# Issuing each image's load of the convolution result from GpSimd's software DMA queue in place of SyncE's queue, in a convolution, Fourier-mixing and feed-forward kernel

## The chip, the cores and the metric

The kernel runs on one core of one Trainium2 chip. The metric is device microseconds (us) of that core for one execution of the whole program. In the names below PE is the matrix engine (TensorE), PEld its weight loads, DVE is VectorE, ACT is ScalarE, POOL is GpSimd, and SP is SyncE, which here does nothing but issue DMAs. "SPq", "DVEq" and "POOLq" are the instruction queues (sequencers) of these engines.

## What is computed

The input is x, 32 images of 96 channels and 56 x 56 points (3136 points, called tokens), float32. Two layers follow each other:

```
h = depthwise_conv7x7(x) + conv_b                       # layer 0
h = LN(h)*ln_g + ln_b;  h = gelu(h @ w1 + b1) @ w2 + b2
t = h * layer_scale + x                                 # residual stream, "t1"
a = relu(BN(LN(t) @ aw1.T));  X = fft over the 3136 tokens   # layer 1, mixing
xr = relu(Re X*r - Im X*i + rb);  xi = relu(Im X*r + Re X*i + ib)
t = t + BN(ifft(xr + j*xi).real @ aw2.T)                # "t2"
out = t + qlinear(relu(qlinear(LN(t), fw1)), fw2)       # fp8 feed-forward
```

## The kernel before

**Two phases.** `conv_phase` computes the convolution for all images, four channels at a time, and stores it to a tensor in HBM, `h_dram` (the profile calls it h_tokens): 24 groups of channels x 112 partitions x (32 images x 28 tokens x 4 channels). `image_phase` then goes through the images. An image is 7 chunks of 448 tokens (`NC = 7`).

**A pipeline over three images.** One turn of the loop in `image_phase` (L616) works on three images at once: image n in part 1 (the first MLP and the first half of the Fourier transform), image n-1 in part 2 (the spectrum and the inverse), image n-2 in part 3 (the second residual and the feed-forward), and it also normalises image n+1. The turns are "start", "first", "second", then a loop of 29 "steady" turns (n = 2 to 30), then "last", "after" and "end". The steps within a turn stand in a table of due times (`STAGES`), shifted for each engine by `LATER`; each engine runs its own sorted list in order and waits on semaphores.

**The steps named here.** M1 (L1037) and M2 (L1043) are the two matmuls of the first MLP. A (L1065 on PE, L810 on ACT) is the outer transform, whose seven results SP stores to `outer_spectrum` (L674). B (L1077) is the inner transform, which reads the tile `inner`; SP loads it back from `outer_spectrum` in two parts (L685), after its stores have landed (L680). SP then loads the tile `back` (L702), which AP (L1106) multiplies at the beginning of the next turn. DVE adds to the result of AP the residual `t_old` (L967), which SP fetches from HBM (L637). S2 (L1113) transposes that sum. POOL computes a reciprocal root for each layer norm (L720), sums and differences of the spectrum (L766) and the normalised tile `h_norm` of the next image (L737, steps L0N).

**The load in question.** `h` is one tile, 112 partitions x 24 groups x 28 x 4 float32. One DMA of 24 x 112 runs of 448 bytes (2688 runs, 1176 KB) fills it from `h_dram`. It is issued at the beginning of a turn, when POOL has normalised the last chunk of the image before (semaphore `h_normed`), since the tile has one copy; DVE waits for it (`h_loaded`) at the first step L0S of the turn (L873), in which it takes the statistics of `h`. SP comes to it after the last steps of the turn before: the stores of A, the two loads of `inner`, and the store of the output image (L707). The first load of all, in "start", has only the barrier between the phases ahead of it, and the load of `x_sb` (L633) behind it.

Of the kernel before, what the change touches and what calls it, by code (L numbers as in the profile page):

```python
# [18 lines left out]
NQ = NTOK // PT  # L19
# [10 lines left out]
CC = 4  # L30
# [22 lines left out]
def blocks(g, kind):  # L53

    pairs = min(PAIRS, NS // 2 - PAIRS * g)
    return pairs + (NS % 2 if g == NG - 1 and kind < 2 else 0)
# [29 lines left out]
def before(n, k, per, ring):  # L86

    if k >= ring:
        return n, k - ring
    return n - 1, max(j for j in range(per) if j % ring == k % ring)  # L90
# [370 lines left out]
def image_phase(nc, x_img, h_dram, t1_dram, g_dram, v_dram, wts, out_img):  # L461
# [8 lines left out]
    with ExitStack() as ctx:  # L470
        def sb(name, shape, dt=F32):
            return ctx.enter_context(nc.sbuf_tensor(name, shape, dt))
# [3 lines left out]
        def signal(name, per, unit=1, first=0):  # L476
            signals.append(Signal(ctx, nc, name, per, unit, first))
            return signals[-1]
# [11 lines left out]
        h = sb("h", [PT, NPART, NQ, CC])  # L490
# [28 lines left out]

        passed = ctx.enter_context(nc.semaphore("passed"))  # L520

        h_loaded = signal("h_loaded", 1, 16)
        x_loaded = signal("x_loaded", 1, 16)

        t1_stored = [signal(f"t1_stored{k}", len(range(k, NC, 4)), 16) for k in range(4)]
# [12 lines left out]
        h_normed = signal("h_normed", NC)  # L538
# [73 lines left out]
        def turns(eng, turn):  # L612
            turn("start", -1)
            turn("first", 0)
            turn("second", 1)
            with eng.Fori(2, NB - 1) as n:  # L616
                turn("steady", n)
            turn("last", NB - 1)
            turn("after", NB)
            turn("end", NB + 1)  # L620
# [6 lines left out]
        def _(sp):  # L627
            def turn(kind, n):
                p1, p2, p3 = (kind in k for k in (PART1, PART2, PART3))
                followed = kind in ("start", "first", "second", "steady")  # L630
# [7 lines left out]
                                 t1_dram[bass.ds(turn_ - 2, 1), :, CW * c:CW * c + CW].rearrange("o c t -> (o c) t")  # L638
                                 ).then_inc(t1_fetched[c % 3].sem, 16)

                if followed:

                    sp.wait_ge(h_normed.sem, h_normed.at(n))
                    sp.dma_start(h[:, :, :, :].rearrange("p k q c -> p k (q c)"),
                                 h_dram[:, :, bass.ds((n + 1) * (NQ * CC), NQ * CC)].rearrange("k p f -> p k f")
                                 ).then_inc(h_loaded.sem, 16)
                if kind == "start":
                    load_x()
                for name, c in orders[kind]["sp"]:
# [26 lines left out]
                    if name == "A" and c == NC - 1:  # L676
# [6 lines left out]
                        first = 2 * PAIRS * H2  # L683
# [20 lines left out]
                if p3:  # L704
# [3 lines left out]
                                 ).then_inc(out_stored.sem, 16)  # L708

            turns(sp, turn)  # L710
            sp.wait_ge(out_stored.sem, out_stored.at(NB + 1))

        @block.gpsimd
        def _(pool):
            def deviation(which, c, ready):

                su = sums[which]
                w = su.shape[1]
                at = w * (c % 2)
                nc.gpsimd.tensor_tensor(scales[which][:, at:at + w], su[:, :, 5], minus_half[:, 0:w], ALU.pow  # L720
                                        ).then_inc(ready.sem, 1)

            def turn(kind, n):
                for name, c in orders[kind]["pool"]:
                    if name == "L0S" and c == NC - 1:
                        pool.wait_ge(ln0_seen.sem, ln0_seen.at(n + 1))
                        deviation(0, 0, ln0_ready)
                    if name == "L0N":
                        if c == 0:
                            pool.wait_ge(ln0_ready.sem, ln0_ready.at(n + 1))  # L730

                        b, j = before(n + 1, c, NC, 3)
                        pool.wait_ge(ht_made.sem, ht_made.at(b, j))
                        pool.sem_inc(passed, 1)
                        for j in range(CH):
                            q = CH * c + j
                            last = nc.gpsimd.tensor_scalar(  # L737
                                h_norm[:, c % 3, j, :].rearrange("p (k c) -> p k c", c=CC), h[:, :, q, :],
                                sums[0][:, q, 3:4], scales[0][:, q:q + 1], ALU.add, ALU.mult)
                        last.then_inc(h_normed.sem, 1)  # L740
                    if name == "T":
                        pool.wait_ge(ln1_seen.sem, ln1_seen.at(n, c))

                        pool.wait_ge(act1_done.sem, act1_done.at(*before(n, 2 * c + 1, 2 * NC, 4)))
                        deviation(1, c, ln1_ready)
                    if name == "S2":
                        pool.wait_ge(ln2_seen.sem, ln2_seen.at(n, c))

                        pool.wait_ge(xn2_done.sem, xn2_done.at(*before(n, c, NC, 2)))
                        deviation(2, c, ln2_ready)  # L750
                        pool.wait_ge(ln2_ready.sem, ln2_ready.at(n, c))
                        pool.sem_inc(passed, 1)
                        at = slice(CH * (c % 2), CH * (c % 2) + CH)
                        nc.gpsimd.tensor_tensor(offsets[:, at], scales[2][:, at], sums[2][:, :, 3], ALU.mult  # L754
                                                ).then_inc(ln2_offset.sem, 1)
                    if name == "B":
                        g, kind = c // KINDS, c % KINDS
                        w = blocks(g, kind)

                        pool.wait_ge(mix_made.sem, mix_made.at(*before(n, 2 * g + 1, ND, 4)))  # L760
                        pool.wait_ge(pm_done.sem, pm_done.at(n, c))
                        pool.sem_inc(passed, 1)
                        for k in range(2):
                            def half(t):
                                return t[:, c % 2, k, 0:w * PT // 2].rearrange("p (s k) -> p s k", s=w)
                            last = nc.gpsimd.tensor_tensor(  # L766
                                both[:, g % 2, kind, 0:w, k * PT // 2:(k + 1) * PT // 2], half(plus), half(minus),
                                ALU.subtract if k else ALU.add)
                        last.then_inc(both_done.sem, 1)

            turns(pool, turn)

        @block.scalar
# [630 lines left out]
```

## Time and profile before

| | |
|---|---|
| time, median of 3 runs | 3881.64 us (3880.57 to 3883.92) |
| time of the profiled execution | 3882.75 us |
| its span (first to last instruction) | 3881.0 us |
| granted TensorE clock, mean of the span | 0.98 |
| busy: PE / DVE / ACT / POOL | 95% / 75% / 64% / 44% of the span |
| DMA | 535.27 MB, mean 138 GB/s |

The convolution takes about the first 580 us, and the turns the rest. Busy times are shares of the whole span; a single turn is read from the timeline of its engines. The duration of a DMA instruction on SP is the time that its issue took, not that of the transfer; "to landing" is the time from the issue until its semaphore was raised.

### The profile page before, as it was taken

Reading aid. Unit: us, or ns where it says so; the run is one execution under the profiler, and the core shown is the slowest. Engines: PE = TensorE matmul, PEld = TensorE weight load, DVE = VectorE, ACT = ScalarE, POOL = GpSimd, SP = SyncE. Lnnn points to the kernel's source line nnn. Section 1 sums busy time; section 2 is a strip of 40 time slices with the busy share of each in tenths; the row PEclk is TensorE's granted clock in tenths of the full one; section 3 lists DMA queues with packets and bytes.
Section 4 is the critical chain, followed back from the end, with each engine's and each line's share of the span. In section 5 each row is a group of like instructions: output and inputs, shape, how many; then the busy total and the mean of one; then the engine's idle time right before and its main releaser. Section 6 shows DMA issues by size and latency. Waiting matters only on the chain.

```text
span 3881.0 us, 82989 instructions
## 1 busy us (share of the span) xinstructions
PE 3703.2 (95%) x21010; PEld 2694.6 (69%) x21010; DVE 2904.3 (75%) x9312; ACT 2464.9 (64%) x5250; POOL 1717.8 (44%) x2439
## 2 busy tenths in 40 slices
PE   4999995999999999999999999999999999999986
PEld 2555543777777777777777777777777777777774
DVE  1333333588888888888888888888888888888875
ACT  2444432566767676766677766767767767766765
POOL 1111153555444444444545544444555445554531
PEclk9999997999999999999999999999999999999996
DMA  7677752545444445545555444555555545555432
GB/s 169 170 188 183 193 143 60 137 124 138 137 135 135 135 137 139 138 136 139 137 138 139 137 137 135 138 139 139 138 138 139 139 137 139 138 139 139 127 107 60
DMA packets 402346, 535.27 MB, mean 138 GB/s; under 512 B 218554, under 2 KB 378794, under 8 KB 382762
## 3 DMA queue, kind: packets, MB, share of 16 engines
q1 hardware_dynamic: 387852, 513.23, 48.5%
q10 hardware_dynamic: 14272, 20.04, 2.4%
q14 instruction: 199, 1.62, 0.1%
q8 instruction: 23, 0.38, 0.0%
HBM read 296.64 MB, written 236.50 MB: 137 GB/s over the span
## 4 chain that ended last, share of the span: by engine, by line
PE 64%; issue 8%; POOL 5%; DVE 4%; DMA 2%; ACT 1%; DVEq 0%; POOLq 0%; SPq 0%; ACTq 0%
PE psum L1043 11%; PE psum L1037 10%; PE psum L1077 8%; PE psum L1057 6%; PE psum L1065 5%; POOL h_norm L737 4%; PE psum L1106 4%; PE psum L1088 3%; PE psum L1099 3%; PE psum L1129 3%; PE psum L1113 2%; PE psum L1136 2%; PE psum L1087 2%; PE psum L1086 2%; PE psum L1049 2%
## 5 line engine op out<-in xcount | busy, mean ns | idle before, releaser
L720 POOL TENSOR_TENSOR scales<-sums,minus_half 112x4 f32<-112x4 f32 (+1 forms) x480 | 638.9, 1333 | 915.7 <-DVE sums L890 829.0
L766 POOL TENSOR_TENSOR both<-plus,minus 128x224 f32<-128x224 f32 (+2 forms) x768 | 463.9, 624 | 735.4 <-DVE minus L956 667.0
L1043 PE MATMUL psum<-hid,w_sb 128*96 128x448 f32 x1344 | 542.2, 539 | 0.1
L1037 PE MATMUL psum<-hn,w_sb 96*128 96x448 f32 x1344 | 540.5, 542 | 0.9 <-ACT hn L787 0.8
L414 PE MATMUL c_psum<-c_xt,c_toeplitz 128*112 128x448 f32 x1152 | 459.6, 542 | 20.3 <-ACT c_toeplitz L343 20.3
L802 ACT ACTIVATE hid<-psum,b_sb 128x448 f32<-128x448 f32 x672 | 411.3, 634 | 86.2 <-PE psum L1037 50.3
L451 DVE TENSOR_SCALAR c_h<-c_psum,c_bias 112x448 f32<-112x448 f32 x192 | 199.0, 1037 | 356.7 <-PE c_psum L414 356.7
L737 POOL TENSOR_SCALAR h_norm<-h,sums,scales 112x96 f32<-112x96 f32 x896 | 455.7, 521 | 0.7 <-PE psum L1030 0.3
L820 ACT ACTIVATE uw<-psum,spec 128x224 f32<-128x224 f32 (+2 forms) x768 | 360.0, 523 | 136.9 <-PE psum L1077 134.2
L1077 PEld LDWEIGHTS psum<-inner_dft,inner 112*128 112x128 f32 x2816 | 367.5, 193 | 59.5 <-issue 50.1
L1037 PEld LDWEIGHTS psum<-hn,w_sb 96*128 96x128 f32 x1344 | 251.1, 191 | 197.9 <-issue 170.0
L1077 PE MATMUL psum<-inner_dft,inner 112*128 112x112 f32 x2816 | 379.0, 276 | 1.2 <-DVE minus L956 1.0
L860 ACT CAST h<-psum 128x448 f16<-128x448 f32 x672 | 314.4, 543 | 76.3 <-PE psum L1129 72.3
L1043 PEld LDWEIGHTS psum<-hid,w_sb 128*96 128x96 f32 x1344 | 211.7, 163 | 214.8 <-issue 201.5
L843 ACT ACTIVATE xn<-t_rows,offsets,scales 112x96 fp8e5<-112x96 f32 x896 | 344.5, 459 | 1.8 <-POOL offsets L754 1.8
L940 DVE SCALAR_TENSOR_TENSOR act<-psum,scales,below 112x192 f32<-112x192 f32 x896 | 309.2, 405 | 38.8 <-PE psum L1057 28.8
L956 DVE SCALAR_TENSOR_TENSOR plus<-psum,spec,uw 128x224 f32<-128x224 f32 (+2 forms) x768 | 324.2, 422 | 10.8 <-ACT uw L820 9.6
L414 PEld LDWEIGHTS c_psum<-c_xt,c_toeplitz 128*112 128x112 f32 x1152 | 195.3, 178 | 197.0 <-issue 197.0
L1057 PE MATMUL psum<-aw_sb,t 96*112 96x192 f32 x1792 | 330.4, 327 | 0.5 <-DVE t L918 0.5
L1065 PE MATMUL psum<-act,outer_dft 113*116 113x192 f32 x1792 | 330.0, 327 | 0.0
L956 DVE SCALAR_TENSOR_TENSOR minus<-psum,spec,uw 128x224 f32<-128x224 f32 (+2 forms) x768 | 323.1, 421 | 0.0
L1057 PEld LDWEIGHTS psum<-aw_sb,t 96*112 96x112 f32 x1792 | 285.5, 177 | 26.9 <-issue 25.8
(103 smaller groups left out, 6851.9 us busy)
## 6 DMA issues: line engine op xcount, KB each, us to landing
outer_spectrum<-outer SPq DMA_DIRECT2D x224, 336.0 KB
inner<-outer_spectrum SPq DMA_DIRECT2D x32, 1764.0 KB, 11.2
c_xpad<-x SPq DMA_DIRECT2D x96, 392.0 KB, 10.4
h_tokens<-c_h SPq DMA_DIRECT2D x24, 1568.0 KB, 7.3
h<-h_tokens SPq DMA_DIRECT2D x32, 1176.0 KB, 18.1
x_sb<-x SPq DMA_DIRECT2D x32, 1176.0 KB, 7.5
residual_stream<-t SPq DMA_DIRECT2D x224, 168.0 KB, 2.2
inner_inverse<-unmixed SPq DMA_DIRECT2D x224, 168.0 KB, 2.2
```

The costliest lines, as they stand in the source:

```text
L414: last = pe.matmul(psum[0:PT, 4 + k % 4, 0:NB * NYB], toeplitz[:, c, half, BR * d:BR * (d + 1), :].rearrange("p t x -> p (t x)"), xt[:, sl ...
L720: nc.gpsimd.tensor_tensor(scales[which][:, at:at + w], su[:, :, 5], minus_half[:, 0:w], ALU.pow).then_inc(ready.sem, 1)
L737: last = nc.gpsimd.tensor_scalar(h_norm[:, c % 3, j, :].rearrange("p (k c) -> p k c", c=CC), h[:, :, q, :], sums[0][:, q, 3:4], scales[0][ ...
L766: last = nc.gpsimd.tensor_tensor(both[:, g % 2, kind, 0:w, k * PT // 2:(k + 1) * PT // 2], half(plus), half(minus), ALU.subtract if k else ...
L802: nc.scalar.activation(hid[:, c % 2, m, :], bank("M1", c, m, CW, 128), ACT.Gelu, bias=b1_sb[:, m:m + 1]).then_inc(gelu_done.sem, 1)
L820: last = nc.scalar.activation(uw[:, c % 2, k, 0:w * PT // 2].rearrange("p (s k) -> p s k", s=w), re, ACT.Identity, bias=spec[:, kind, shif ...
L956: last = nc.vector.scalar_tensor_tensor(out=dst[:, c % 2, k, 0:w * PT // 2].rearrange("p (s k) -> p s k", s=w), in0=im, scalar=spec[:, kin ...
L1037: pe.matmul(bank("M1", c, m, CW, 128), w1_sb[:, m * 128:(m + 1) * 128], hn[:, c * CW:(c + 1) * CW], start=True, stop=True).then_inc(m1_mad ...
L1043: last = pe.matmul(dst, w2_sb[:, m, :], hid[:, c % 2, m, :], start=(m == 0), stop=(m == KF - 1))
L1057: last = pe.matmul(dst[:, j * H2:(j + 1) * H2], t1[:, c % 4, at:at + PT], aw1_sb[:, :], start=True, stop=True)
L1065: last = pe.matmul(dst[:, j * H2:(j + 1) * H2], outer_dft[:, CH * c + 2 * m + j, :], act1[:, (2 * c + m) % 4, j, :], start=True, stop=True)
L1077: last = pe.matmul(dst[:, u * PT:(u + 1) * PT], inner[:, at:at + 128], inner_dft[:, :], start=True, stop=True)
```

## The change

The wait and the DMA of `h` leave SP's list and stand, word for word, at the beginning of POOL's list for the same turns. POOL issues DMAs through its own queue, whose descriptors are written by software on that engine; no other DMA of this kernel uses it. The semaphore `h_loaded` is made outside the list of signals that SP raises by one image's worth at the beginning, and its count starts accordingly (`first=1`).

```diff
@@ image_phase
-        h_loaded = signal("h_loaded", 1, 16)
+        h_loaded = Signal(ctx, nc, "h_loaded", 1, 16, first=1)
@@ sync: turn(kind, n)
-                if followed:
-
-                    sp.wait_ge(h_normed.sem, h_normed.at(n))
-                    sp.dma_start(h[:, :, :, :].rearrange("p k q c -> p k (q c)"),
-                                 h_dram[:, :, bass.ds((n + 1) * (NQ * CC), NQ * CC)].rearrange("k p f -> p k f")
-                                 ).then_inc(h_loaded.sem, 16)
@@ gpsimd: turn(kind, n)
+                if kind in ("start", "first", "second", "steady"):
+                    pool.wait_ge(h_normed.sem, h_normed.at(n))
+                    pool.dma_start(h[:, :, :, :].rearrange("p k q c -> p k (q c)"),
+                                   h_dram[:, :, bass.ds((n + 1) * (NQ * CC), NQ * CC)].rearrange("k p f -> p k f")
+                                   ).then_inc(h_loaded.sem, 16)
                 for name, c in orders[kind]["pool"]:
```

SP's instructions at the beginning of a steady turn, before the change (ISA and REGISTER_ALU rows are waits and address arithmetic):

```order
L616 ISA
L644 ISA
L644 DMA h<-h_tokens 112x24x112
L658 ISA
L637 ISA
L637 DMA t_old<-residual_stream 96x448
```

And the same place of SP's list in the changed kernel, where line numbers are lower by six from here on:

```order
L616 ISA
L637 ISA
L637 DMA t_old<-residual_stream 96x448
L652 REGISTER_ALU
L637 ISA
L637 DMA t_old<-residual_stream 96x448
```

The load of `h` and its wait are gone, and the fetches of `t_old` are the first DMAs of the turn.

POOL's instructions at the beginning of a steady turn, in the changed kernel:

```order
L616 ISA
L720 ISA
L720 DMA h<-h_tokens 112x24x112
L746 ISA
L748 ISA
L714 TENSOR_TENSOR scales<-sums,minus_half 112x4
L753 TENSOR_TENSOR offsets<-scales,sums 112x4
```

Before the change the first of POOL's instructions in a steady turn are these:

```order
L749 ISA
L720 TENSOR_TENSOR scales<-sums,minus_half 112x4
L754 TENSOR_TENSOR offsets<-scales,sums 112x4
L747 REGISTER_ALU
L749 REGISTER_ALU
L720 TENSOR_TENSOR scales<-sums,minus_half 112x4
```

The DMA now stands ahead of the reciprocal root and the offset of the first layer norm of part 3, and right behind the last step L0N of the turn before.

## Rows read from the trace of the kernel before

**Rows 1.** The page: busy time, share and instructions of each engine
```profile
PE 3703.2 (95%) x21010; PEld 2694.6 (69%) x21010; DVE 2904.3 (75%) x9312; ACT 2464.9 (64%) x5250; POOL 1717.8 (44%) x2439
```

**Rows 2.** Busy time by stretch (PE, PEld, DVE, ACT, POOL), clock, DMA share, GB/s
```profile
1600.00:1700.00 100.00, 99.45 (x611) 76.01 (x610) 85.54 (x289) 69.97 (x154) 50.00 (x76) 1.00 0.51 139
```

**Rows 3.** The tile h: issues, who waited for them, time to landing
```profile
L644 SPq DMA_DIRECT2D h<-h_tokens x32: 326/340/420, 601.6 to 3554.1; - x32
...
  DMA h<-h_tokens: 17.7, 1
...
DMA to landing us min/median/max: 6.4/18.1/20.0
```

**Rows 4.** SP's DMA issues around one boundary of two steady turns
```profile
1661.89 0.65 SPq L702 DMA_DIRECT2D back<-inner_inverse  x2
1662.65 3.01 SPq L674 DMA_DIRECT2D outer_spectrum<-outer  x4
1672.12 1.05 SPq L685 DMA_DIRECT2D inner<-outer_spectrum  x2
1673.43 0.33 SPq L707 DMA_DIRECT2D out<-result  x1
1674.43 0.34 SPq L644 DMA_DIRECT2D h<-h_tokens  x1
1675.10 12.44 SPq L637 DMA_DIRECT2D t_old<-residual_stream  x1
```

**Rows 5.** PE's timeline at the same boundary
```profile
1669.44 1.01 PE L1106 MATMUL psum<-outer_inv,back 115*96 115x112 f32 x8 [0.18 <-DMA back<-inner_inverse]
1670.29 2.42 PE L1043 MATMUL psum<-hid,w_sb 128*96 128x448 f32 x6
1673.04 0.54 PE L1113 MATMUL psum<-ident,t 96*112 96x96 f32 x4 [0.33 <-DVE t L967]
...
1679.37 1.04 PE L1077 MATMUL psum<-inner_dft,inner 112*128 112x112 f32 x8
```

**Rows 6.** DVE's first instruction of that turn
```profile
1672.36 0.62 DVE L967 TENSOR_TENSOR t<-psum,t_old 96x448 f32<-96x448 f32 x1 [5.46 <-issue]
```

**Rows 7.** The loop's branch on two sequencers (duration ns; first and last start)
```profile
L616 POOLq COMPARE_BRANCH  x1: 45/45/45, 1658.1 to 1658.1; - x1
L616 POOLq FUSED_REGOPS  x1: 59/59/59, 1658.4 to 1658.4; - x1
...
L616 DVEq COMPARE_BRANCH  x1: 63/63/63, 1666.0 to 1666.0; - x1
L616 DVEq FUSED_REGOPS  x1: 74/74/74, 1672.0 to 1672.0; - x1
```

**Rows 8.** POOL's timeline around the boundary
```profile
1658.34 2.62 POOL L737 TENSOR_SCALAR h_norm<-h,sums,scales 112x96 f32<-112x96 f32 x4
1675.90 1.01 POOL L720 TENSOR_TENSOR scales<-sums,minus_half 112x4 f32<-112x4 f32 x1 [14.94 <-DVE sums L890]
...
1683.35 1.27 POOL L766 TENSOR_TENSOR both<-plus,minus 128x224 f32<-128x224 f32 x2 [0.96 <-DVE minus L956]
```

**Rows 9.** POOL's normalising instruction, all of the run (ns min/median/max)
```profile
L737 POOL TENSOR_SCALAR h_norm<-h,sums,scales x896: 411/419/1435, 621.1 to 3638.9; 112x96 f32<-112x96 f32 x180
```

**Rows 10.** Busy time by stretch at the boundary (last two: DMA share, GB/s)
```profile
1662.25:1669.75 7.50, 7.32 (x30) 4.42 (x29) 3.60 (x6) 6.33 (x12) 0.00 (x0) 1.00 0.92 249
...
1670.50:1672.75 2.25, 2.21 (x6) 0.65 (x4) 0.39 (x1) 0.00 (x0) 0.00 (x0) 1.00 0.03 7
```

**Rows 11.** DMA issues of the boundary and of the whole run, KB, us to landing
```profile
inner<-outer_spectrum SPq DMA_DIRECT2D x1, 672.0 KB, 5.3
...
residual_stream<-t SPq DMA_DIRECT2D x224, 168.0 KB, 2.2
```

**Rows 12.** The chain that ended last, at the first load; SP's issue behind it
```profile
601.57 8.87 DMA h<-h_tokens
...
601.99 3.85 SPq L633 DMA_DIRECT2D x_sb<-x  x1
```

## Prediction, made before the changed kernel ran

> **What bounds the kernel.** I read the page's busy times first: PE is busy 95% of the span, POOL 44% [rows 1]. A mean over stages says little, so I took a stretch of steady turns: there PE is busy 99.45 of 100 us at full clock, while the DMA engines are busy half of the time [rows 2]. A steady turn is thus bound by PE, which works through its list in order: whatever makes one of its instructions wait is added to the turn, and all that could be gained is 0.55 us in 100.
>
> Next I asked who waits for the load that is moved. It is issued 32 times, and one of them is waited for, 17.7 us; the others land after 18.1 us in the median, unnoticed [rows 3]. So an earlier landing is worth nothing after the first. What counts is what the moved load collides with. The timelines around one boundary of two turns show that. SP issues `back` at 1661.89, four stores of the outer spectrum from 1662.65, both loads of `inner` at 1672.12 when these stores have landed, the output at 1673.43 and only then `h`, at 1674.43 [rows 4]. PE's first AP starts at 1669.44 after a wait of 0.18 us for `back`: that load has no slack at all. The next wait is 0.33 us for DVE's L967, and B, which needs `inner`, starts at 1679.37 [rows 5]. DVE is late there because it stands 5.46 us in "issue" [rows 6]: its branch back to the beginning of the loop runs at 1666.0 and its next instruction at 1672.0 [rows 7]. POOL's branch costs 0.3 us [rows 7]; POOL ends its last L737 at 1658.34 + 2.62 = 1660.96 and then has nothing to do until 1675.90 [rows 8].
>
> **What moves, and where to.** On POOL the wait for `h_normed` is a wait for its own last instruction, so the DMA starts at 1661.0, not at 1674.43: 13.4 us earlier, and 0.9 us ahead of `back`. It happens at the 29 boundaries into a steady turn, and three times earlier.
>
> *What leaves SP.* An issue of 0.34 us, and with it what follows: SP is held 12.44 us in the next issue, a fetch of `t_old` [rows 4], behind the queued loads. No wait of PE hangs on these fetches in [rows 5]; I count nothing for it, and the gain that it might bring is a rival below.
>
> *POOL's own time.* No row shows POOL writing descriptors. Below stands SP's 0.34 us for the same DMA [rows 4]. Above I take POOL's work per element: L766 does 224 elements of each partition in 0.635 us (1.27 us for two, [rows 8]), 2.8 ns each; L737 does 96 in 0.419 us [rows 9], 4.4 ns each. At one such step for each of the 2688 runs the writing takes 7.5 to 11.7 us (an estimate). The gap is 1675.90 - 1661.0 = 14.9 us, so POOL's own time is covered, and costs nothing up to 14.9 us; beyond that L720 is late, then the offsets, ACT's normalising and PE's next transposes behind it. I take 7.5 us.
>
> *DMA at the boundary.* Alone, the load lands after 6.4 us at best [rows 3]; a small store needs 2.2 us [rows 11]; the difference, 4.2 us, is the work that it puts on the DMA engines. From 1662.25 to 1669.75 these are 92% busy with `back` and the stores; a hole of 2.25 us follows, in which SP waits for the stores (share 0.03) [rows 10]. If the writing runs from 1661.0 to 1668.5, most of the load meets `back`. From below the delay of `back` is 0, if the 112 long rows of `back` yield only to a few of the 2688 short runs: 7 rows on each of 16 engines against 168 runs, one run to a row, is 7/168 of 4.2 us = 0.2 us. From above it is all 4.2 us. I take a third, 1.4 us: nearer to the lower end, since the descriptors come a few at a time. PE already waits 0.33 us for DVE just behind, and that swallows as much: 1.4 - 0.33 = 1.1 us a turn.
>
> *DMA behind `back`.* The stores are pushed too, by at most 4.2 us, and with them `inner`. Its first part lands 5.3 us after 1672.12 [rows 11], at 1677.4, 1.95 us ahead of B at 1679.37 [rows 5]. Of 4.2 us, 1.95 are slack, and 1.4 have already moved PE; 0.85 us is the most that could be left. I take nothing.
>
> *The first load.* It lies on the chain that ended last, with 8.87 us [rows 12]. Written by POOL in 7.5 to 11.7 us and landing 2.2 us later, it takes 9.7 to 13.9 us: 0.8 to 5.0 us more; the load of `x_sb`, issued behind it before [rows 12], now runs beside it. I take 3 us. From below it is -2.5 us (the best landing, 6.4).
>
> *Sum.* 29 x 1.1 + 3 = 35 us on the profiled execution's 3882.75 us, 3918. That execution is 1.1 us above the median of the runs, so I forecast 3917 us, 0.9% slower.
>
> **Two rules of the Trainium skill.** The page "DMA: Bandwidth & Descriptors", section "Anatomy of one DMA — SWDGE (gpsimd) path", holds that writing descriptors is a small part of a DMA's time and that many can be written before it shows. No run so far shows it. By that page the whole load stands in its queue about 1 us after 1661.0, beside all of `back`; the sum by it is that of the second rival.
>
> The page "SBUF — State Buffer", section "Who interferes with whom", holds that VectorE in its two-port modes shuts GpSimd out of a shared port, so that a DMA of GpSimd waits for its descriptors. The trace has no such DMA yet; by that page the writing is stretched while DVE works, which is until 1672.36 - 5.46 = 1666.9 [rows 6], and its sum goes towards that of the third rival.
>
> **Rivals.**
>
> *Nothing to be seen (27%).* The long rows of `back` give way to single short runs (0.2 us, above), or the writing ends so late that the load falls into the hole at 1670.5 and behind it. The 0.33 us that PE waits anyway cover it. For it speaks that the hole and POOL's gap are there; against it that POOL is ready 0.9 us ahead of `back`. Only the first load is left: 3885 us (3879 to 3889).
>
> *The load goes ahead of `back` (12%).* If POOL writes as fast as SP's queue, all 4.2 us go ahead or in equal shares: 29 x (4.2 - 0.33) + 3 = 115 us, 3997 us.
>
> *POOL comes late (11%).* It decides from 14.9 us of writing, 5.5 ns a run; L737's 4.4 ns are not far. At 20 us each turn loses 5.1 us, and the first load 20 + 2.2 - 8.9 = 13 us: 29 x 5.1 + 13 = 161 us, 4043 us. Against it: L766's 2.8 ns.
>
> *Faster (8%).* SP, free of the 12.44 us, issues the fetches of `t_old` and the stores of `t1` behind them at once. If what PE loses in a turn hangs on these, up to 0.55 us in each of 29 turns comes back, 16 us: 3866 us. It decides from 0.1 us a turn, which is more than the first load costs. Against it: PE's waits at the boundary name `back` and DVE, and both stand ahead of the stretch in which SP is held.
>
> **How the numbers follow.** My forecast has 42%; its own range, with a delay of 0.7 to 2.5 us, is 3893 to 3948 us. The range of 3876 to 3998 us takes in the rivals without effect and with the whole delay, and leaves out the late POOL and the gain (19%). About 0.2%, 8 us, is what a measurement of this kernel can tell from no change. Slower by more: 42 + 12 + 11%, 65%; within it: nearly all of the 27%, 26%; faster: 8% and a little of the first rival, 9%.
>
> **What the profile after would show.** POOL's DMA instruction should start within 0.3 us of the end of the last L737 and take 7 to 12 us; if it takes more than 14.9, or L720 starts later than DVE's sums allow, POOL is the bound. The wait of L1106 for `back` should grow from 0.18 to about 1.6 us and the wait for DVE at L1113 vanish; if neither moves, the load has not disturbed `back`. B should wait for nothing. SP's issue of `t_old` should fall from 12.44 us to about 0.3. The first wait of DVE for `h` should be about 3 us above 17.7. A forecast of "slower" is wrong if the DMA engines serve `back` first, or if POOL's descriptors come out after 1669.

## The result, and the profile after

| | before | after |
|---|---|---|
| median of 4 runs, us | 3882.0 (3880.57 to 3883.92) | 3974.27 (3970.07 to 3980.87) |
| profiled span, us | 3881.0 | 3974.0 |
| mean granted clock | 0.980 | 0.974 |

The change made the kernel slower: ratio 1.0239, 95% interval 1.0221 to 1.0257, +92 us. The direction was forecast, the size (+35 us) was less than half of it.

In the page, PE stays the bound, with 25 us more of busy time and 68 us more of anything else [rows 1]. The second fence has its queues (packets, MB, share of 16 engines): the load is now on a software queue, in 288 packets of some 4.2 KB each time; before, it was 2688 packets of 448 bytes.

```profile
PE 3728.4 (94%) x21010; PEld 2703.1 (68%) x21010; DVE 2915.3 (73%) x9312; ACT 2467.3 (62%) x5250; POOL 1784.7 (45%) x2471
```

```profile
q1 hardware_dynamic: 301324, 474.69, 42.2%
q0 software_dynamic: 9216, 38.54, 3.3%
```

The tile h (instructions with ns min/median/max, who waited, time to landing) answers [rows 3]. POOL's instruction takes 1.3 to 1.6 us, and the load lands after 12.1 us in the median. The one wait for it grew from 17.7 to 21.4 us.

```profile
L720 POOL DMA_DIRECT2D h<-h_tokens x32: 1338/1622/1632, 604.2 to 3635.4; - x32
...
  DMA h<-h_tokens: 21.4, 1
...
DMA to landing us min/median/max: 8.0/12.1/13.6
```

One boundary, first POOL's timeline [rows 8] and SP's [rows 4]. POOL issues the load 0.96 us after its last L736, and SP issues `back` at 1695.68 and the stores from 1696.44, as before. But `inner` follows 14.5 us behind `back`, where it was 10.2. The fetches of `t_old` behind it are no longer held for 12.44 us; two go out at once.

```profile
1692.07 3.62 POOL L736 TENSOR_SCALAR h_norm<-h,sums,scales 112x96 f32<-112x96 f32 x4
1696.65 1.38 POOL L720 DMA_DIRECT2D h<-h_tokens  x1 [0.96 <-POOL h_norm L736]
```

```profile
1695.68 0.65 SPq L696 DMA_DIRECT2D back<-inner_inverse  x2
1696.44 3.22 SPq L668 DMA_DIRECT2D outer_spectrum<-outer  x4
1710.19 0.79 SPq L679 DMA_DIRECT2D inner<-outer_spectrum  x2
...
1712.26 0.92 SPq L637 DMA_DIRECT2D t_old<-residual_stream  x2
```

PE at the same boundary [rows 5]: L1105, the AP step, no longer waits for `back`. L1112 waits 2.53 us for DVE's first sum, where it was 0.33. Behind that, six matmuls of L1036 take 3.78 us; twelve of the same took 4.67 us before the wait.

```profile
1698.61 4.67 PE L1036 MATMUL psum<-hn,w_sb 96*128 96x448 f32 x12
1703.12 0.93 PE L1105 MATMUL psum<-outer_inv,back 115*96 115x112 f32 x8
...
1708.83 0.54 PE L1112 MATMUL psum<-ident,t 96*112 96x96 f32 x4 [2.53 <-DVE t L966]
...
1710.33 3.78 PE L1036 MATMUL psum<-hn,w_sb 96*128 96x448 f32 x6
```

The stretches (columns as in [rows 2]) say why: PE is busy for 1.31 of 3.83 us, and then the granted clock stands at 0.50, that is 1.2 GHz in place of 2.4, until 1713.

```profile
1705.00:1708.83 3.83, 1.31 (x4) 0.33 (x2) 0.67 (x2) 0.00 (x0) 0.00 (x0) 1.00 0.69 198
...
1710.30:1711.00 0.70, 0.70 (x3) 0.39 (x2) 0.67 (x5) 0.00 (x0) 0.00 (x0) 0.50 0.00 0
```

DVE's two instructions around its branch, and the branch on its sequencer [rows 6, 7]. The L991 that runs while POOL issues takes 0.55 us, the usual is 0.33. From the ALU_OP to the branch it is now 0.5 us, before it was 0.1. From the branch to the next instruction it is 7.1 us, before 6.0.

```profile
1697.54 0.55 DVE L991 TENSOR_SCALAR y<-y,fb_q 96x448 f16<-96x448 f16 x1 [0.44 <-ACT y L864]
...
1708.16 0.62 DVE L966 TENSOR_TENSOR t<-psum,t_old 96x448 f32<-96x448 f32 x1 [7.04 <-issue]
```

```profile
L616 DVEq ALU_OP  x1: 40/40/40, 1700.1 to 1700.1; - x1
L616 DVEq COMPARE_BRANCH  x1: 63/63/63, 1700.6 to 1700.6; - x1
L616 DVEq FUSED_REGOPS  x1: 74/74/74, 1707.7 to 1707.7; - x1
```

The queues in two stretches of this boundary (packets, MB, share of 16 engines). From 1696 to 1701 there is `back` on q1 alone, and nothing of the load, which was issued at 1696.65. From 1703 to 1707 the load has 81.2%, and q1, which then carries the stores, 20.2%. Instruction code, by its time DVE's, comes on q14 in the same stretch.

```profile
q1 hardware_dynamic: 119, 1.20, 90.8%
...
q0 software_dynamic: 213, 0.90, 81.2%
q1 hardware_dynamic: 269, 0.20, 20.2%
q14 instruction: 2, 0.02, 1.4%
```

Over 20 steady turns (1300 to 3300 us; waits in us, times, longest), PE's waits of before, PE's waits of after, and SP's wait for the stores, before and after:

```profile
PE psum L1113 <- DVE t L967: 7.3, 17, 0.8
PE psum L1106 <- DMA back<-inner_inverse: 2.5, 8, 0.7
```

```profile
PE psum L1112 <- DVE t L966: 40.0, 20, 3.0
PE psum L1076 <- DMA inner<-outer_spectrum: 8.4, 10, 1.5
PE psum L1029 <- POOL h_norm L736: 4.1, 19, 0.3
```

```profile
SPq L680 <- DMA outer_spectrum<-outer: 117.6, 20, 6.5
```

```profile
SPq L674 <- DMA outer_spectrum<-outer: 196.6, 20, 10.4
```

The stores take 3.95 us longer in each turn, and PE waits for DVE and for `inner` at the boundary, not for `back`.

The table below is worked out from the instruction and clock records of each trace: means in us over 28 steady turns, each from PE's branch to its next (`inner` issued: after PE's branch; DVE's branch: to the next instruction). Half a stretch at half clock is lost, so idle time and half of the last column together should be the growth of the turn: for the changed kernel 2.06 + 0.98 = 3.04 of 3.09 us. Times 29 that is 60 us of idle time and 28 us of clock, of the 92. The other rows are the experiments; they ran on several chips, on which the kernel before has 3877 to 3891 us, up to 0.3 us a turn from the first row.

| kernel | turn | PE idle | wait for DVE | wait for `inner` | `inner` issued | DVE's branch | at half clock |
|---|---|---|---|---|---|---|---|
| before | 98.88 | 0.63 | 0.42 | 0 | 8.47 | 5.92 | 0 |
| after | 101.97 | 2.69 | 2.05 | 0.42 | 12.65 | 6.65 | 1.95 |
| load ahead of S2 (e1) | 99.38 | 1.13 | 0.96 | 0 | 8.53 | 6.04 | 0 |
| SyncE, behind `back` (e2) | 102.62 | 3.33 | 1.80 | 1.20 | 13.72 | 7.23 | 1.71 |
| counted from zero (e9) | 99.48 | 1.18 | 0.91 | 0 | 8.22 | 5.92 | 0 |
| after, padded (e10) | 102.51 | 3.16 | 0.95 | 1.92 | 13.05 | 6.11 | 1.83 |
| load ahead of B (e7) | 99.55 | 0.70 | 0.35 | 0 | 8.53 | 5.86 | 0 |
| ScalarE's queue (e8) | 101.76 | 2.64 | 1.20 | 1.15 | 8.06 | 6.42 | 1.58 |
| e12: S2, padded, first load on SP | 98.80 | 0.60 | 0.38 | 0 | 8.12 | 5.59 | 0 |
| half early (e13) | 99.73 | 1.36 | 0.96 | 0.08 | 10.71 | 6.46 | 0.12 |
| DVE late 1.1 us (e11) | 99.32 | 1.16 | 1.06 | 0 | 8.27 | 5.72 | 0 |
| DVE late 1.8 us (e14) | 101.20 | 2.05 | 1.91 | 0 | 8.41 | 5.86 | 1.83 |
| DVE late 2.6 us (e15) | 102.93 | 2.79 | 2.54 | 0 | 8.20 | 5.70 | 3.90 |

### The profile page after: what moved, and what is told of

The parts are those of the page before. It is cut to its first block, busy times and chain, and to the rows that moved or that the text cites. A ratio compares the mean times of both kernels' runs of the same rounds, so it can differ in the third digit from the quotient of the medians.

```text
span 3974.0 us, 82961 instructions
## 1 busy us (share of the span) xinstructions
PE 3728.4 (94%) x21010; PEld 2703.1 (68%) x21010; DVE 2915.3 (73%) x9312; ACT 2467.3 (62%) x5250; POOL 1784.7 (45%) x2471
## 4 chain that ended last, share of the span: by engine, by line
PE 53%; POOL 10%; DMA 8%; issue 7%; DVE 5%; ACT 1%; SPq 0%; POOLq 0%; DVEq 0%; ACTq 0%
PE psum L1036 9%; POOL h_norm L736 9%; PE psum L1042 8%; PE psum L1076 8%; DMA outer_spectrum<-outer 5%; PE psum L1056 4%; PE psum L1064 4%; PE psum L1105 4%; PE psum L1087 3%; PE psum L1128 3%; DMA inner<-outer_spectrum 2%; PE psum L1098 2%; PE psum L1135 2%; PE psum L1086 2%; PE psum L1112 1%
## 5 line engine op out<-in xcount | busy, mean ns | idle before, releaser
L1036 PE MATMUL psum<-hn,w_sb 96*128 96x448 f32 x1344 | 560.8, 559 | 0.9 <-ACT hn L786 0.8
L736 POOL TENSOR_SCALAR h_norm<-h,sums,scales 112x96 f32<-112x96 f32 x896 | 473.4, 542 | 0.7 <-PE psum L1029 0.3
L1036 PEld LDWEIGHTS psum<-hn,w_sb 96*128 96x128 f32 x1344 | 259.0, 197 | 207.8 <-issue 180.0
## 6 DMA issues: line engine op xcount, KB each, us to landing
h<-h_tokens POOLq DMA_DIRECT2D x32, 1176.0 KB, 12.1
```

The costliest lines, as they stand in the source:

```text
L736: last = nc.gpsimd.tensor_scalar(h_norm[:, c % 3, j, :].rearrange("p (k c) -> p k c", c=CC), h[:, :, q, :], sums[0][:, q, 3:4], scales[0][ ...
L1036: pe.matmul(bank("M1", c, m, CW, 128), w1_sb[:, m * 128:(m + 1) * 128], hn[:, c * CW:(c + 1) * CW], start=True, stop=True).then_inc(m1_mad ...
```

## The experiments

Theory A: the early load collides at the boundary with the stores of the outer spectrum, whose landing releases `inner`, and with DVE's code; PE, which has no slack, waits. Rivals: B, GpSimd's own work delays something; C, the software queue itself is the cause, by its long packets. Two theories came up on the way: P, the place of DVE's branch in its code, and H, PE's clock falls because PE idles. Ratios are to runs of the kernel before on the same chip; its own median there was 3884 (e1 to e4), 3884 (e9, e10, e5, e7), 3877 (e8, e11 to e13) and 3891 us (e14, e15).

**e1, GpSimd issues later.** In the steady turns the load stands ahead of GpSimd's second step of S2; elsewhere as in the changed kernel.

```
 def turn(kind, n):
...
     if kind in ("start", "first", "second"):
         load_h()
     for name, c in orders[kind]["pool"]:
         if steady and (name, c) == ("S2", 1):
             load_h()
```

> POOL still issues every load, but in steady turns only behind the root and offset of the first S2 step, about 16 us later than in the changed kernel, when the stores of the outer spectrum have landed and the first part of inner is under way. Theory A (the early load collides with those stores and with the fetch of DVE's code at the loop's branch; POOL's own 1.6 us cost nothing): the loss of the steady turns goes, the longer first load stays: 3884 to 3892 us, wait of L1112 for DVE back at 0.3 to 0.5 us a turn. Rival B (POOL's writing of descriptors is the cost, wherever it stands): 3945 to 3975 us. Rival C (a load on the software queue crowds out whatever runs beside it): it now runs beside inner's second part and the output, 3920 to 3975 us.

Measured: 3902.15 us, 1.0045 (1.0028 to 1.0062), +18. `inner` is issued as early as before, PE's idle time falls from 2.69 to 1.13 us and there is no half clock. Four fifths of the loss is thus where the load is issued. The time is 10 us above what A expected; e9, e5 and e12 are about these.

**e2, SyncE issues at the early place.** SyncE's hardware queue carries the load right behind `back`, ahead of the stores; for this the last steady turn is written out behind the loop.

```
             sp.dma_start(back[rows, :, :].rearrange("m q c -> m (q c)"), spectrum[rows, :]
                          ).then_inc(back_loaded.sem, 16)
+        if kind in ("second", "steady") and ahead:
+            load_h(n + 1)
```

> No software queue: SP issues the load of steady turns on its own queue, right behind back at the end of the turn before, ahead of the last two stores of the outer spectrum. SP's program has one steady turn written out behind its loop, since the last one loads nothing. Theory A: the stores are pushed by the load's 4 to 5 us, inner with them, and DVE's fetch runs beside the load: 3940 to 3990 us. Rival B: POOL writes no descriptors, so 3878 to 3888 us. Rival C: 3878 to 3900 us.

Measured: 4007.55 us, 1.0327 (1.0305 to 1.035), +124, above the range that A gave. `inner` is issued 5.25 us late. GpSimd and the software queue have no part in this kernel, so an early load costs without them. It takes another path, though. SP, which spent 3.01 us on issuing the four stores in [rows 4], now spends 8.72 on them, over 6 of these on the first, and the last store is issued 7.9 us after PE's branch, where it was 1.6:

```profile
1700.70 8.72 SPq L676 DMA_DIRECT2D outer_spectrum<-outer  x4
```

So this run can't show that B has no part in the changed kernel; e12 and e7 bear on that.

**e3 and e4, two turns in one pass of the loop,** after and, as control, before.

```
-with eng.Fori(2, NB - 1) as n:
-    turn("steady", n)
+with eng.Fori(0, (NB - 3) // 2) as m:
+    turn("steady", m * 2 + 2)
+    turn("steady", m * 2 + 3)
+turn("steady", NB - 2)
```

> The changed kernel with two steady turns in the body of the loop on every engine (14 passes, and one turn behind it), so that 15 boundaries in place of 29 have a branch. Theory A, with the fetch of DVE's code as the larger part: at 14 boundaries DVE has nothing to fetch by a jump, L1112 does not wait there (1.6 us less than now) and the clock does not fall (1.0 us in the mean): about 36 us less than the changed kernel, 3930 to 3945 us. If the late inner is the larger part, the wait only moves to B: 3960 to 3978 us. Rival B: as the changed kernel, 3968 to 3980 us.

> The kernel before with two steady turns in the body of the loop: the control for the run before. What PE loses at the boundary to DVE's branch (0.42 us a turn) goes at 14 of them: 6 us less, 3873 to 3879 us. If the longer programs cost something of their own, 3882 to 3890 us.

Measured: 4059.69 us, 1.046 (1.0443 to 1.0478), and 3994.42 us, 1.029 (1.0273 to 1.0307). Both expectations missed: the longer loop costs the kernel before 110 us by itself. PE's waits in the control say how, over ten passes:

```profile
PE psum L1039 <- issue: 62.0, 10, 6.7
```

With a loop body of twice the length it is PE that stands 6.2 us in "issue" behind its own branch, as DVE does in [rows 6] and as PE doesn't with one turn. The Trainium skill, "Runtime: NRT & Kernel Launch", section "Instruction fetch mechanics", says that a taken branch out of the window of loaded code forces a fetch before the engine goes on; these rows agree, with 6.2 us, though they show the wait and not the fetch. The pair doesn't tell the theories apart.

**e9, one line of the change alone.** The changed kernel counts `h_loaded` from zero. With that line DVE's loop body is one register instruction shorter, 442 in place of 443. Here SyncE still loads.

```
-h_loaded = signal("h_loaded", 1, 16)
+h_loaded = Signal(ctx, nc, "h_loaded", 1, 16, first=1)
```

> The kernel before with one line of the change alone: the semaphore h_loaded is counted from zero and not from its first credit. SyncE still issues every load. VectorE's loop body is then one register instruction shorter, as in the changed kernel and in the run with the load ahead of S2. In both of those VectorE's branch at the end of the loop came 0.42 us behind the instruction ahead of it, and 0.07 us in the kernel before, in each turn. Theory P (the place of the branch in VectorE's code costs that 0.35 us): the same 0.42 shows here, and since S2 waits for VectorE at nearly every boundary, 29 x 0.35 = 10 us, 3890 to 3894. Rival (the 0.35 us comes from GpSimd's load, by contention): 0.07 stays, and the time is that of before, 3882 to 3884.

Measured: 3897.77 us, 1.0035 (1.0021 to 1.0048), +14, where P gave +8 to +12: P holds, a little under-sized. DVE's sequencer at one boundary shows the branch 0.4 us behind the instruction ahead of it, and its length from there is that of before, 5.9 us:

```profile
L616 DVEq ALU_OP  x1: 40/40/40, 1671.3 to 1671.3; - x1
L616 DVEq COMPARE_BRANCH  x1: 62/62/62, 1671.7 to 1671.7; - x1
L616 DVEq FUSED_REGOPS  x1: 74/74/74, 1677.6 to 1677.6; - x1
```

In every turn the gap is 0.42 us, and 0.07 in the kernel before. It is 0.42 in the three kernels with 442 instructions (after, e1, e9), and 0.07 in those with 443, 444 or 446 (the other rows of the table). So what was left in e1 came mostly from a line that moves no transfer: 0.6 us a turn. Part of the 0.6 is PE's wait for POOL's `h_norm`, 0.20 us a turn where it was 0.06.

**e10, the changed kernel with DVE's loop body made longer again,** by a wait that is always fulfilled (444 instructions).

```
+    if steady:
+        dve.wait_ge(h_loaded.sem, h_loaded.at(n) - 5)
     dve.wait_ge(h_loaded.sem, h_loaded.at(n + 1))
```

> The changed kernel with one more wait on VectorE in a steady turn, for a count that was reached long before, so that VectorE's loop body has as many instructions as in the kernel before. Theory P: the branch comes 0.07 us behind its predecessor again; 29 x 0.35 = 10 us less than the changed kernel, up to 18 less if the shorter wait also spares some of the stretches at half clock: 3956 to 3966. Rival: 3970 to 3978 as the changed kernel.

Measured: 3990.31 us, 1.0287 (1.0271 to 1.0303). The branch did come 0.07 us behind its predecessor, but nothing was gained, and P's forecast missed; the time is 16 us above the changed kernel, 14 when each is taken against its own kernel before. PE's waits over 20 turns:

```profile
PE psum L1079 <- DMA inner<-outer_spectrum: 38.0, 20, 2.9
PE psum L1115 <- DVE t L967: 17.1, 18, 1.5
```

The wait for DVE fell from 40.0 to 17.1 us, and the one for `inner` rose from 8.4 to 38.0. So in the changed kernel DVE's lateness mostly covers that of `inner`, and `inner` is the last to come. Costs that stand beside each other at one boundary don't add. `inner` is issued 0.4 us later still here; why was not found.

**e5, the first load alone on GpSimd;** DVE's loop body has 444 instructions.

> The kernel before, with the first load alone issued by GpSimd, and the others by SyncE. VectorE's loop body keeps its count of instructions. Theory A says that this load is waited for by VectorE with nothing beside it, and that its landing takes 12.1 us in place of 8.9: with the start of the issue VectorE's first statistics came 5.8 us later in the changed kernel, so 3882 + 6 = 3887 to 3890. Rival (later stages of the first turns have slack that swallows it): 3882 to 3885.

Measured: 3885.35 us (11 runs), 1.0006 (0.9997 to 1.0015): 1.7 us, at most 6. A's 5 to 8 us missed, and the rival holds: the later statistics of the first image are swallowed for the greater part.

**e7, the load in a quiet place:** the first on SyncE, those of the steady turns ahead of GpSimd's second step of B. Waits that are always fulfilled bring DVE's loop body to 446 instructions.

```
...
     for name, c in orders[kind]["pool"]:
+        if steady and (name, c) == ("B", 1):
+            load_h()
...
```

> The first load on SyncE, and the 30 others on GpSimd's software queue: those of the steady turns not at the turn's start but ahead of GpSimd's second step of B, some 25 us later, where back, the stores of the outer spectrum and inner have been through; VectorE's loop body keeps its count of instructions. Theory A (the loss is the collision at the turn's start, not the software queue): the loss goes, 3880 to 3886, and SyncE's wait for the stores is 5.7 us a turn again. Theory C (the software queue itself costs, by GpSimd's writing or its long packets, wherever it is used): 3900 or more.

Measured: 3903.47 us, 1.0051 (1.0037 to 1.0065), +20. `inner` is on time, and PE's waits at the boundary are those of before; still each turn is 0.67 us longer. A's time misses. C's is met, but not "wherever it is used", as e12 shows: the cause here is one instruction of DVE. Its timeline in this kernel, POOL's, and DVE's at the same step of the kernel before:

```profile
1693.17 1.83 DVE L996 TENSOR_SCALAR h<-h,fb_q 128x448 f16<-128x448 f16 x3 [0.48 <-ACT h L872]
```

```profile
1693.57 1.36 POOL L727 DMA_DIRECT2D h<-h_tokens  x1
```

```profile
1684.14 1.11 DVE L980 TENSOR_SCALAR h<-h,fb_q 128x448 f16<-128x448 f16 x3 [0.45 <-ACT h L860]
```

The three take 1.83 us in place of 1.11, and end at 1695.00, just behind the end of POOL's issue at 1694.93. Over 20 turns it is the last of the three that is longer, 1.08 us in the mean in place of 0.32. PE's weight loads then wait for what DVE does behind it, 0.6 us a turn, two waits over 20 turns that the kernel before doesn't have; the profile counts PE as busy meanwhile, so the column of idle time hardly shows them:

```profile
PEld psum L1069 <- DVE act L956: 6.3, 21, 0.3
PEld psum L1083 <- DVE t L983: 5.6, 20, 0.3
```

The same hold on DVE shows in the changed kernel at L991. The Trainium skill, "SBUF — State Buffer", section "Who interferes with whom", says of VectorE in its two-port modes and GpSimd: "Whoever issues first gets the shared pair for the whole instruction; the other fully blocks". The rows agree, with VectorE as the one that is blocked. So B was right about this place; in the changed kernel it is 0.2 us of DVE's time a turn.

**e12, the same ahead of the second step of S2,** with DVE's loop body again at 446 instructions.

> The first load on SyncE, the other 30 on GpSimd's software queue, in the steady turns ahead of its second step of S2; VectorE's loop body has as many instructions as before. Theory A with P: what was left over in the run with the load ahead of S2 (18 us) was the place of VectorE's branch in its code (14 us, as the semaphore counted from zero showed alone) and the first load (2 us): 3882 to 3887. Rival (the software queue has a price of its own even there): 3892 to 3900.

Measured: 3877.68 us (11 runs) where before has 3876.85, 1.0001 (0.9992 to 1.001). That is +0.8, where A with P gave 0 to +5. The software queue at a place where DVE has no such instruction, DVE's branch 0.07 us behind its predecessor as before, and the first load on SyncE: no loss is left, and none of SP's freed time is a gain either. PE's waits over 20 turns are those of before, with the 0.2 us a turn for `h_norm`:

```profile
PE psum L1142 <- DVE t L984: 7.0, 20, 0.6
PE psum L1059 <- POOL h_norm L749: 4.0, 20, 0.3
```

None of the runs beats the kernel before.

**e8, ScalarE's hardware queue,** at the beginning of its turn, in packets of 448 bytes; SP's issue of the load is gone.

```
+if kind in ("start", "first", "second", "steady"):
+    act.wait_ge(h_normed.sem, h_normed.at(n))
+    act.dma_start(h[:, :, :, :].rearrange("p k q c -> p k (q c)"),
...
```

> ScalarE issues the load at the beginning of its turn, on a hardware queue of its own: as early as in the changed kernel (some 2 us behind TensorE's branch, when back is issued and the stores are), but in single runs of 448 bytes and without the software queue. VectorE's loop body is that of before. Theory A (the loss is where the load collides, whatever queue it is on): the stores of the outer spectrum are slowed, inner is issued some 4 us late again: 3940 to 4000. Rival C (the software queue's joined packets of 4480 bytes push the stores' 768-byte packets aside, and short ones would share fairly): inner is issued less than 2 us late, 3885 to 3920.

Measured: 3966.65 us, 1.0227 (1.0212 to 1.0243), +90, nearly the changed kernel's loss. By its time A holds, and neither GpSimd nor the software queue is needed for the loss. But C's sign is there too: `inner` is issued on time, at 8.06 us, so the stores were not slowed. That short packets spared them isn't shown, since the load also comes later: ACT issues it 2.2 us after PE's branch, where POOL issued it 0.9 us ahead of that branch in the changed kernel, and a tenth of its packets have started 6.1 us after the branch, where it was 5.1 (means of 20 turns from the DMA records). By then the stores are nearly through. The load then meets `inner` itself, whose first part takes 9.9 us to land (KB, median us, 1300 to 3300 us), where [rows 11] have 5.3:

```profile
inner<-outer_spectrum SPq DMA_DIRECT2D x19, 672.0 KB, 9.9
```

```profile
PE psum L1076 <- DMA inner<-outer_spectrum: 23.9, 17, 2.3
PE psum L1112 <- DVE t L966: 21.7, 19, 2.0
```

Another transfer pays; that `inner` is late in PE's eyes stays.

**e13, half of the load early,** 12 of the tile's 24 parts (the expectation miscounts them), the other half ahead of S2.

```
+if kind in ("start", "first", "second", "steady"):
+    load_h(0, NPART // 2)
...
+    if steady and (name, c) == ("S2", 1):
+        load_h(NPART // 2, NPART)
```

> The changed kernel with the load cut in two in the steady turns: 24 of the 48 channel groups' worth, one half of the bytes, at the turn's start, the other half ahead of GpSimd's second step of S2; VectorE's loop body is as long as before, so the whole dose is the padded kernel's 3990. Theory A, loss in proportion to the bytes that collide: about 3936. Theory A with slack (in the kernel before, inner lands some 2 us before TensorE needs it, so that half the delay would be covered): 3888 to 3910. Rival (any load there costs the same, by GpSimd's work or the queue's start): 3970 or more.

Measured: 3913.02 us, 1.0091 (1.0076 to 1.0106), +36, a third of the whole dose (e10, +107). It lies between the two forms of A: against the 3882 us that both assumed for before, slack gave +6 to +28 and proportion +54. Slack is nearer, and the place agrees with it: `inner` is issued 2.2 us late, and PE waits 0.08 us a turn for it. What is left is DVE, with a branch of 6.46 us.

**e11, e14, e15, idle time alone.** The kernel before, no transfer changed; at the start of a steady turn DVE adds a constant tile to itself, a sum that nobody needs (the code is that of e15). The count from zero of e9 is in these kernels too; with the addition DVE's loop body has 444 instructions, and its branch comes 0.07 us behind its predecessor.

```
-h_loaded = signal("h_loaded", 1, 16)
+h_loaded = Signal(ctx, nc, "h_loaded", 1, 16, first=1)
...
+    if kind == "steady":
+        twice = outer_dft[0:PT, :, :].rearrange("p q m -> p (q m)")[:, 0:2300]
+        nc.vector.tensor_tensor(nothing[:, :], twice, twice, ALU.add, saturate=False)
```

> The kernel before, no transfer changed; VectorE does an addition that nobody needs (900 elements a partition, some 2 us) at the start of each steady turn, ahead of the first sum that S2 waits for. TensorE then idles about 2 us at that place in each turn, as in the changed kernel. Theory H (the clock falls because TensorE idles there): stretches at half clock appear at a part of the boundaries as in the changed kernel, 29 x 1.9 = 55 us of idle and 10 to 30 us of clock, 3945 to 3970. Rival (the clock falls with the load's collision and not with the idle time): no stretch at half clock, 3930 to 3942.

> As the run with an addition of 900 elements on VectorE, with 1600 elements: that addition took 1.1 us and moved TensorE's idle time from 0.63 to 1.16 us a turn; this one should take 1.95 us and give an idle time near 2.1 us a turn. Still no transfer is changed. Without any fall of the clock 29 x 1.5 = 44 us over before, 3922 to 3928. Theory H (idle time at the boundary is enough for the clock to fall): some boundaries show a stretch at half clock, 5 to 25 us more, 3930 to 3953.

> The same with 2300 elements, some 2.8 us, and an idle time near 3.0 us a turn, about as much as in the changed kernel (2.69) and its padded form (3.16). Without a fall of the clock 29 x 2.4 = 70 us over before, 3946 to 3954. Theory H: stretches at half clock as in those kernels, about 1 us a turn lost, 3965 to 3985. If the clock stays full here, the stretches at half clock in the changed kernel come from something else than the idle time.

Measured: 3892.56 us, 1.0042 (1.0027 to 1.0058), for 900 elements; 3947.39 us, 1.0143 (1.0124 to 1.0162), for 1600; 3995.97 us, 1.027 (1.0251 to 1.0289), for 2300. The first took 1.10 us and not 2, gave only 1.16 us of idle time, showed no half clock and decided nothing. The other two show it, at 14 and at 27 of 28 boundaries, where the changed kernel has it at 12: idle time alone is enough, as H says, since no transfer is moved here. Against this chip's kernel before they lose 56 and 105 us; H gave 48 to 71 and 83 to 103, the other form 40 to 46 and 64 to 72. One boundary of the last, PE's timeline and two stretches:

```profile
1707.19 0.54 PE L1117 MATMUL psum<-ident,t 96*112 96x96 f32 x4 [2.17 <-DVE t L971]
...
1708.82 3.63 PE L1041 MATMUL psum<-hn,w_sb 96*128 96x448 f32 x6
```

```profile
1704.00:1708.00 4.00, 1.82 (x11) 0.98 (x10) 3.95 (x3) 0.15 (x1) 0.00 (x0) 0.98 1.01 245
1708.00:1710.00 2.00, 2.00 (x8) 1.52 (x7) 1.48 (x10) 0.33 (x1) 0.00 (x0) 0.50 0.92 229
```

The turn of e14 grew by 2.32 us: 1.42 of idle time and 0.92 of clock. That of e15 grew by 4.05: 2.16 and 1.95. The first row of the table is from another chip; by the medians of this one the loss is 1.9 and 3.6 us for each of 29 turns. So a wait on PE at this place has cost up to some 1.7 times what the wait itself shows.

## Why the prediction was wrong

**What bounds the kernel: right.** PE's list is the bound, no other load of `h` than the first is waited for, and what counted was what the load collides with.

**The moment of the issue: nearly.** POOL started 0.96 us behind its last normalising instruction, not 0.3; the DMA came just behind the issue of `back`.

**POOL's own time: the size wrong, the conclusion right.** 1.3 to 1.6 us, not 7.5 to 11.7; the price per element of arithmetic says nothing about descriptors. It was covered, but for DVE's L991, which it held 0.2 us a turn. The first of the two rules that the prediction weighed, the Trainium skill's "DMA: Bandwidth & Descriptors", "Anatomy of one DMA — SWDGE (gpsimd) path", that writing is a small part, agrees with the trace, at 1.6 of the 12.1 us to landing. The load beside all of `back`, which the prediction drew from it, did not come. The second, of VectorE's two-port modes, showed the other way round here: GpSimd's issue held VectorE (0.55 us for L991 where 0.33 is usual), and no issue took longer than 1.63 us.

**The collision with `back`: the step that failed.** "If the writing runs from 1661.0 to 1668.5, most of the load meets `back`", 1.1 us a turn, 32 of the 35 us. None of it was there. `back` had q1 and the engines to itself, PE's wait for it went from 2.5 us in 20 turns to none, and the load's first packets came when `back` was through. The wait for DVE, which a late `back` was to swallow, grew from 0.33 to 2.53 us.

**The direction: right, by another path.** The prediction named as a sign against "slower" that the DMA engines serve `back` first. They did, and the kernel was slower all the same. As far as the forecast rests on `back`, its direction was luck.

**Behind `back`: the term that was mis-sized.** The prediction bounded it ("pushed too, by at most 4.2 us", 1.95 us of it slack) and then took nothing, because `back` was to have moved PE already. The push was nearly the whole bound: `inner` is issued 4.18 us later in the turn. Less the slack of 1.95 that is 2.2 us, and PE's idle time grew by 2.06: 60 us where the sum had 0. "B should wait for nothing" missed as well, with 0.42 us a turn. The wait stood mostly in front of S2, under DVE's name; e10 took part of it away there, and it came back under that of `inner`. How the 2.06 us are split stays open. DVE alone was some 1.3 us late (0.35 and 0.73, below, and the 0.2 of L991); between e11 and e14 that would read as about 0.9 us of idle time, an estimate. `inner` alone would give the 2.2.

**What the prediction had no term for.** DVE's branch: 0.35 us from its place in the code (e9, 14 us alone), and 0.73 us more from the branch to the next instruction, while the load has 81% of the DMA engines. The prediction read "issue" in [rows 6] as a constant. No run isolated the 0.73 us: the kernels with a load at that place have 6.1 to 7.2 us, the others 5.6 to 6.0. And the clock: 0.98 us a turn, 28 us, which [rows 2] with a clock of 1.00 gave no sign of, and which idle time alone brings (e14, e15).

**The first load: 3 us was about right, by luck.** The chain has 12.09 us for it, where [rows 12] have 8.87; in the end 1.7 us are lost (e5). The reason was not POOL's writing, whose instruction took 1.5 us here: the load of `x_sb` now goes out 0.6 us ahead of it, and the first packets of `h` start 4.9 us behind their issue, when those of `x_sb` run out.

```profile
604.17 12.09 DMA h<-h_tokens
```

**SP's freed time: right.** The fetches of `t_old` go out at once, and nothing was gained, here or in e12.

**The rivals.** "The load goes ahead of `back`" comes near in time (3997 us) by the wrong mechanism: it has PE wait for `back`. Neither a late POOL nor a gain appeared, and "nothing to be seen" needed another place of the issue, as e12 has it.

## What to carry to other kernels

Before a transfer that nobody waits for is moved earlier, follow every transfer behind the new place to its last consumer, and where the bound on the push is larger than the slack, don't put the term at nothing. A wait on the engine that has no slack costs more than the wait when its clock falls behind it. Two late things at one place hide each other, so removing one may give nothing (e10). Compare the loop bodies of all engines before the cause is sought in the transfer: here one register instruction less cost 14 us.

## What the runs showed of the hardware

- The software queue joined ten runs of 448 bytes into one packet of 4480 bytes, and its load then left the stores on the hardware queue 20.2% of the engines. With the runs apart, and the load some 1 us later (e8), the stores were not slowed; which of the two did it isn't shown.
- The first packet of the software queue's load came 2.1 us behind the issue in the quiet place (e7) and 5.5 us behind it at the boundary, where it followed `back` (means of 20 turns, worked out from the DMA records).
- The branch back to the beginning of the loop cost DVE some 6 us at each pass, with 443 instructions in a turn. ACT lost 0.2 us with 315 instructions and, with two turns in a pass (e4), 6.1 us with 619; PE lost 6.2 us there and nothing with one turn; POOL lost 0.2 us with 151 and with 296. That the length of the loop body decides is argued from these rows.
- At PE's idle time of 1.2 us a turn (e1, e9, e11) the granted clock of the boundary stayed at 2.4 GHz; at 2.05 us (e14) it was 1.2 GHz behind half of the boundaries and at 2.79 us (e15) behind nearly all. Spread over two waits, 3.16 us (e10) and 3.33 us (e2) brought it behind 12 and 13 of 28.
- A two-byte TENSOR_SCALAR of DVE was held until POOL's DMA issue ended: 1.08 us in place of 0.32 (e7), and PE's weight loads behind it by 0.6 us a turn.
